# Distance attention with every product in 64x64 quadrants of TensorE, tokens transposed by VectorE and transfers

**Trace summary.** The page is one execution under the profiler, slowest core; times in us unless marked ns, Lnnn a source line. Parts: engine busy times, 40 slices in busy tenths (PEclk is TensorE's granted clock), DMA queues, the critical chain, the costliest instruction groups (busy, mean ns, idle before and its releaser), DMA issues. The chain is left out here.

```text
span 1777.3 us, 43271 instructions; the slowest of 8 cores (1750.3 to 1777.3 us)
## 1 busy us (share of the span) xinstructions
PE 1632.5 (92%) x18328; PEld 927.7 (52%) x18328; DVE 994.7 (56%) x2814; ACT 950.9 (54%) x1300; POOL 557.8 (31%) x431
## 2 busy tenths in 40 slices
PE   3899999999999899999999999999875889987998
PEld 1566666666666534444444444444363245555997
DVE  5466667776775545555555555555433767524554
ACT  1133334434434387777777777777732056644553
POOL 1033354354354553345436344443101001000000
PEclk9788899999999899999999999999976589988999
DMA  6334323433411100510000000000003333000001
GB/s 175 86 89 100 86 79 91 111 88 88 111 38 61 54 25 25 152 25 13 13 13 13 13 19 13 13 13 7 1 1 72 49 56 56 2 1 12 4 4 27
DMA packets 82445, 84.30 MB, mean 47 GB/s; under 512 B 55868, under 2 KB 58172, under 8 KB 80700
## 3 DMA queue, kind: packets, MB, share of 16 engines
q1 hardware_dynamic: 82248, 81.48, 18.2%
HBM read 59.33 MB, written 22.12 MB: 46 GB/s over the span
## 5 line engine op out<-in xcount | busy, mean ns | idle before, releaser
L1266 ACT ACTIVATE b_e<-b_scores,b_k 128x1024 f32<-128x1024 f32 x256 | 271.2, 1110 | 144.3 <-PE b_scores L1164 144.2
L1274 ACT ACTIVATE b_e<-b_e 128x1024 f32<-128x1024 f32 x256 | 256.0, 1055 | 0.0
L1164 PE MATMUL b_scores<-b_y,b_xt 64*128 64x512 f32 x1024 | 254.5, 615 | 1.6 <-DVE b_y L1333 1.3
L1177 PE MATMUL b_attn<-b_e,b_xn 128*64 128x512 f32 x1024 | 247.9, 605 | 0.0
L1037 POOL TENSOR_TENSOR b_sc<-b_sc,b_minus_half 128x8 f32<-128x8 f32 x64 | 105.3, 1645 | 373.8 <-DVE b_sc L1314 373.8
L1164 PEld LDWEIGHTS b_scores<-b_y,b_xt 64*128 64x128 f32 x1024 | 88.0, 186 | 123.2 <-issue 90.0
L2237 DVE TENSOR_REDUCE c_top<-c_rows 128x1 f32<-128x512 f32 (+3 forms) x192 | 102.1, 554 | 49.8 <-PE c_rows L1892 31.4
L2133 ACT ACTIVATE c_p<-c_keys 128x512 f32<-128x512 f32 (+3 forms) x192 | 89.6, 491 | 68.3 <-PE c_keys L1911 43.1
L1177 PEld LDWEIGHTS b_attn<-b_e,b_xn 128*64 128x64 f32 x1024 | 62.0, 136 | 119.3 <-issue 114.1
L335 PE MATMUL a_front<-a_image,a_kern 128*64 128x512 f32 x384 | 97.9, 647 | 6.9 <-DVE a_kern L719 6.9
L2519 DVE COPY w_filt<-w_made 128x512 f32<-128x512 f32 x64 | 66.7, 1051 | 57.7 <-PE w_made L2447 57.7
(11 more groups left out here) (330 smaller groups left out, 3194.2 us busy)
## 6 DMA issues: line engine op xcount, KB each, us to landing
a_land<-x_cf_dram SPq DMA_DIRECT2D x32, 512.0 KB, 7.5
x_scratch<-a_x1w SPq DMA_DIRECT2D x64, 256.0 KB, 2.0
a_xr<-x_half_dram SPq DMA_DIRECT2D x16, 512.0 KB, 9.1
a_xh<-x_scratch SPq DMA_DIRECT2D x128, 64.0 KB, 2.7
b_x2in<-x_scratch SPq DMA_DIRECT2D x32, 256.0 KB, 2.7
r_m_in<-stu_m_dram SPq DMA_DIRECT2D x4, 1024.0 KB, 13.0
bounce_scratch<-c_parts SPq DMA_DIRECT2D x8, 384.0 KB, 4.3
c_qs<-bounce_scratch SPq DMA_DIRECT2D x24, 128.0 KB, 5.0
```

The lines of the kernel that those rows point to most:

```text
L1164: t = pe.matmul(scores[:, kb % 2, h * HT:(h + 1) * HT], xt[h * C:(h + 1) * C, m % 2, kb * P:(kb + 1) * P], y[h * C:(h + 1) * C, m % 2, :], ...
L1177: t = pe.matmul(attn[h * C:(h + 1) * C, m % 2, :], xn[:, m % 3, kb, 0, :], e2[:, kb % 4, h * HT:(h + 1) * HT], start=(kb == 0), stop=(kb = ...
L1266: act.activation(e1[:, kb % 4], scores[:, kb % 2], ACT.Exp, bias=k2[:, m % 2, b, at:at + 1]).then_inc(S["e1"], 1)
L1274: act.activation(e2[:, kb % 4], e1[:, kb % 4], ACT.Exp).then_inc(S["e2"], 1)
```

**Timings so far.**

| | before |
|---|---|
| device time, median of 3 executions | 1760.94 us (1760.27 to 1762.87) |
| span of the profiled execution, slowest of 8 cores | 1777.3 us (cores 1750.3 to 1777.3) |
| PE matmul busy | 1632.5 us, 92% |
| VectorE busy | 994.7 us, 56% |
| ScalarE busy | 950.9 us, 54% |
| GpSimd busy | 557.8 us, 31% |
| scores: the two halves of a key block, both passes (x1024) | 254.5 us |
| weighted sums (x1024) | 247.9 us |
| first and second exponential (x256 each) | 271.2 and 256.0 us |

**Reference program.**

```python
def _L2_attn_ref(inputs, rotation_params, entangle_params, Wq, Wk, Wv):
    rotated = jnp.einsum('bsd,de->bse', inputs, rot)
    entangled = jnp.einsum('bsd,de->bse', inputs, ent)
    Q = jnp.einsum('bsd,ed->bse', rotated, Wq)
    K = jnp.einsum('bsd,ed->bse', entangled, Wk)
    V = jnp.einsum('bsd,ed->bse', inputs, Wv)
    q2 = jnp.sum(Q * Q, axis=-1)
    k2 = jnp.sum(K * K, axis=-1)
    qk = jnp.einsum('bqd,bkd->bqk', Q, K)
    dist2 = q2[:, :, None] + k2[:, None, :] - 2.0 * qk
    scores = jnp.exp(-GAMMA * dist2)
    attn = jax.nn.softmax(scores, axis=-1)
    return jnp.einsum('bqk,bkd->bqd', attn, V)
...
x = x + _L0_conv_ref(_gn(x), ...)
x = x + _L1_conv_ref(_gn(x), ...)
t = _to_tokens(x)
t = t + _L2_attn_ref(_ln_t(t), ...)
t = t + _L2_ffn_ref(_ln_t(t), ...)     # batch statistics over all 32 samples, then a recurrence
t = t + _L3_attn_ref(_ln_t(t), ...)
t = t + _L3_ffn_ref(_ln_t(t), ...)
```

**Patch.** Every product of the attention now uses a 64x64 quadrant of TensorE: rows 0-63 or 64-127 by columns 0-63 or 64-127. A score of a key block is four products instead of two, and so is a weighted sum, whose two row halves go to separate PSUM banks; VectorE copies one bank to SBUF and adds the other. The transposes on TensorE are gone: VectorE transposes 32x32 blocks of the normalised tokens in SBUF, and 16 transfers from SBUF to SBUF put the blocks in their places for each sample, in two copies. The tokens are then in another order within a sample, so the residual is loaded a second time in that order, and the four own samples are stored by 16 transfers instead of 8. The moments and the output values move to the `work` banks. GpSimd writes the normalised tokens once instead of twice. Constant loads for later stages are spread over 11 samples.

```diff
...
+        later["first_turned"]()
...
-                later["first_transposes"]()
             outer(q, 0)
+            outer(q, 1)
             if not c:
                 later["first_norm_products"]()
-            outer(q, 1)
...
-        xn = sb("xn", [P, 3, NT, 2, C])
+        x2res = sb("x2res", [P, 2, NT, C])
+        xn = sb("xn", [P, 3, NT, C])
+        tr = sb("tr", [P, 2, 2, NT * SIDE])
...
-        k2 = sb("k2", [P, 2, 2, P])
+        norms = sb("norms", [P, 2, NT * SIDE])
+        k2 = sb("k2", [P, 2, NT])
...
+        half_sum = sb("half_sum", [P, HT])
...
+    def by_tile(rows, m):
+        return xt[rows, m % 2].rearrange("p (q n) -> p n q", n=NT)
...
+        def load_residual(m):
+            if m < 2:
+                sp.wait_ge(x2_stored[0], 32)
+            sp.dma_start(x2res[:, m % 2], d["x2"][m].rearrange("q (n c) -> (q n) c", c=C).rearrange("(i p) c -> p i c", p=P))\
+                .then_inc(res_loaded[m % 2], 16)
         def store(m):
             sp.wait_ge(S["t3"], m + 1)
-            rows = d["t3"][m].rearrange("(jj j yp x) c -> jj yp j x c", jj=4, yp=2, x=SIDE)
+            rows = d["t3"][m].rearrange("(jj j yp xh x) c -> j xh yp x jj c", jj=4, j=4, yp=2, xh=2)
             for n in range(NT):
-                sp.dma_start(rows[n // 2, n % 2], t3[:, m % 2, n, :]).then_inc(t3_stored[m % 2], 16)
+                for yp in range(2):
+                    sp.dma_start(rows[n // 2, n % 2, yp], t3[yp:P:2, m % 2, n, :]).then_inc(t3_stored[m % 2], 16)
+        def turn(m):
+            sp.wait_ge(S["turned"], m + 1)
+            if m >= 2:
+                sp.wait_ge(S["s"], (m - 1) * KB)
+            for a in range(4):
+                for b in range(2):
+                    for copy in range(2):
+                        at = copy * C + b * SIDE
+                        sp.dma_start(xt[at:at + SIDE, m % 2, a * QT:(a + 1) * QT], tr[a * SIDE:(a + 1) * SIDE, m % 2, b])\
+                            .then_inc(xt_loaded[m % 2], 16)
...
+        def first_turned():
+            for m in range(2):
+                turn(m)
...
         def main():
             for m in range(ALL):
+                if m + 2 < ALL:
+                    turn(m + 2)
                 if m < OWN:
...
-            for r in range(copies):
-                pool.tensor_tensor(out[r], cen[k][:, :, 1:C], scale, ALU.mult).then_inc(S[done], 1)
+            pool.tensor_tensor(out, cen[k][:, :, 1:C], scale, ALU.mult).then_inc(S[done], 1)
...
-        def transposes(m):
-            pe.wait_ge(S["xn0"], 2 * m + 2)
-            if m:
-                pe.wait_ge(S["y_ev"], m)
-            else:
-                pe.wait_ge(S["weights"], 2)
+        def quadrants():
+            return [(slice(r * C, (r + 1) * C), slice(c * C, (c + 1) * C), r, c) for r in range(2) for c in range(2)]
+        def quarter(m, h, j):
+            return xt[j * C:(j + 1) * C, m % 2, (2 * h + j) * QT:(2 * h + j + 1) * QT]
+        def norm_products(m):
+            pe.wait_ge(xt_loaded[m % 2], 16 * TURNS * (m // 2 + 1))
             if m >= 2:
                 pe.wait_ge(S["t3"], m - 1)
-            for n in range(NT):
-                t = pe.transpose(work[:, n // 4, n % 4 * P:(n % 4 + 1) * P],
-                                 xn[:, m % 3, n].rearrange("p r c -> p (r c)"), ident.ap())
-            t.then_inc(S["xn_t"], 1)
-        def quarter(m, h, j):
-            return xt[j * C:(j + 1) * C, m % 2, h * HT + j * QT:h * HT + (j + 1) * QT]
-        def norm_products(m):
-            pe.wait_ge(S["xt_ev"], m + 1)
+            elif m == 0:
+                pe.wait_ge(S["weights"], 2)
+                pe.wait_ge(S["set_up"], 6)
             for h in range(2):
-                for j in range(2):
-                    t = pe.matmul(work[:, j, h * QT:(h + 1) * QT], w_z[j * C:(j + 1) * C, :], quarter(m, h, j), start=True, stop=True)
+                for rows, cols, j, c in quadrants():
+                    t = pe.matmul(work[cols, j, h * QT:(h + 1) * QT], w_z[rows, cols], quarter(m, h, j), start=True, stop=True)
             t.then_inc(S["z"], 1)
         def project(m):
             pe.wait_ge(S["prod"], m + 1)
-            for h in range(2):
-                for j in range(2):
-                    pe.matmul(work[h * C:(h + 1) * C, j, 0:QT], w_y[j * C:(j + 1) * C, :], quarter(m, h, j), start=True, stop=False)
-            for h in range(2):
-                for j in range(2):
-                    rows = slice(j * C, (j + 1) * C)
-                    pe.matmul(work[h * C:(h + 1) * C, j, 0:QT], minus[rows, :], prod[rows, j, h, :], start=False, stop=True)
-            for q in range(P // SIDE):
-                part = slice(q * SIDE, (q + 1) * SIDE)
-                for b in (1, 0):
-                    rows = slice(b * C, (b + 1) * C)
-                    t = pe.matmul(work[part, b, QT:QT + P], minus[rows, 0:SIDE],
-                                  prod[rows, 1 - b].rearrange("p h (n t) -> p (h n) t", n=2)[:, :, part], start=True, stop=True)
+            for rows, cols, j, h in quadrants():
+                pe.matmul(work[cols, j, 0:QT], w_y[rows, :], quarter(m, h, j), start=True, stop=False)
+            for rows, cols, j, h in quadrants():
+                pe.matmul(work[cols, j, 0:QT], minus[rows, 0, :], prod[rows, j, h, :], start=False, stop=True)
+            for rows, cols, b, h in quadrants():
+                t = pe.matmul(work[cols, b, QT:HT].rearrange("p (n t) -> p t n", n=NT), minus[rows, 1 - b, :], prod[rows, 1 - b, h, :],
+                              start=True, stop=True)
             t.then_inc(S["y"], 1)
         def score(m, g):
...
                 if n >= 2:
                     pe.wait_ge(S["e1"], n - 1)
-                for h in range(2):
-                    t = pe.matmul(scores[:, kb % 2, h * HT:(h + 1) * HT], xt[h * C:(h + 1) * C, m % 2, kb * P:(kb + 1) * P],
-                                  y[h * C:(h + 1) * C, m % 2, :], start=True, stop=True)
+                for rows, cols, h, c in quadrants():
+                    t = pe.matmul(scores[cols, kb % 2, h * HT:(h + 1) * HT], by_tile(rows, m)[:, kb, cols],
+                                  y[rows, m % 2, :], start=True, stop=True)
                 t.then_inc(S["s"], 1)
         def weigh(m, g):
             if g == 0 and m == 0:
                 pe.wait_ge(tail_done, ALL)
-            if g == 0 and m >= 2:
-                pe.wait_ge(S["mom_ev"], m - 1)
+            if g == 0 and m:
+                pe.wait_ge(S["ot"], m)
             for kb in (2 * g, 2 * g + 1):
                 pe.wait_ge(S["e2"], m * KB + kb + 1)
-                for h in range(2):
-                    t = pe.matmul(attn[h * C:(h + 1) * C, m % 2, :], xn[:, m % 3, kb, 0, :], e2[:, kb % 4, h * HT:(h + 1) * HT],
+                for rows, cols, a, h in quadrants():
+                    t = pe.matmul(attn[cols, a, :], xn[rows, m % 3, kb, :], e2[rows, kb % 4, h * HT:(h + 1) * HT],
                                   start=(kb == 0), stop=(kb == KB - 1))
                 t.then_inc(S["av"], 1)
         def out_values(m):
             pe.wait_ge(S["ot"], m + 1)
-            for n in (3, 0, 1, 2):
-                out = attn[:, m % 2, n * 2 * CV:(n + 1) * 2 * CV] if n < 3 else work[:, 1, QT:QT + 2 * CV]
-                t = pe.matmul(out, ot[:, n * P:(n + 1) * P], w_v.ap(), start=True, stop=True)
+            if m:
+                pe.wait_ge(S["mom_ev"], m)
+            for k in range(4):
+                for rows, cols, h, c in quadrants():
+                    t = pe.matmul(work[cols, h, k * CV:(k + 1) * CV], ot[rows, k * P + c * C:k * P + (c + 1) * C], w_v[rows, h * CV:(h + 1) * CV], start=True, stop=True)
             t.then_inc(S["o_t"], 1)
         def moments(m):
             pe.wait_ge(S["u"], m + 1)
-            for n in range(NT):
-                t = pe.matmul(attn[n % 2 * C:(n % 2 + 1) * C, m % 2, MOM_AT:MOM_AT + C], u_slot(m)[:, n, :], u_slot(m)[:, n, :],
-                              start=(n < 2), stop=(n >= NT - 2))
+            for n in range(0, NT, 2):
+                for rows, cols, a, odd in quadrants():
+                    t = pe.matmul(work[cols, a, MOM_AT:MOM_AT + C], u_slot(m)[rows, n + odd, :], u_slot(m)[rows, n + odd, :],
+                                  start=(n == 0), stop=(n == NT - 2))
             t.then_inc(S["mom"], 1)
...
         def main():
             score(0, 0)
             for m in range(ALL):
                 more = m + 1 < ALL
                 score(m, 1)
+                weigh(m, 0)
                 if m:
                     out_values(m - 1)
-                weigh(m, 0)
-                if more:
-                    transposes(m + 1)
                 score(m, 2)
+                weigh(m, 1)
                 if more:
                     norm_products(m + 1)
-                weigh(m, 1)
                 score(m, 3)
...
-        def transposed(m):
-            dve.wait_ge(S["xn_t"], m + 1)
```

(121 more changed lines are left out.)

11 lines of the change are left out of this document (5 added, 6 removed).

**Estimate beforehand.** The prediction took TensorE to bound the attention, with 18.5 us a sample instead of 20.66: 1761 - 31 x 2.16 + 6 = 1700 us. It stated 1698 us, range 1670 to 1738.

**Outcome.** New time over old: 1.0072, so slower.

The kernel became slightly slower instead of clearly faster: 1771.74 us (median of four executions; 1769.69 to 1778.63) against 1760.61 us (four executions, 1759.90 to 1762.87), a ratio of 1.0072 with a 95% interval of 1.0049 to 1.0094.

A forecast was written before the change was run, and what follows sets the result against it.

The forecast's parts named there:

- TensorE bounds the sample: Attention: in 300 us TensorE is busy 294.79 us and ScalarE 232.74 us, and a sample takes 20.66 us.
- uniform quadrants: Attention products: 1.77 us instead of 1.92 us for each of eight groups, 1.2 us less a sample.
- 0.48 us group of short products: Doubt about the quadrant gain: four quadrant products of 256 columns took 0.48 us, which scaled to a group is again 1.92 us.
- the forecast's sum for TensorE: TensorE's work per attention sample after removed transposes and shorter products: about 18.0 us.
- the output values and the moments: Small attention products on TensorE: expected to gain about 0.1 us together per sample.
- the loop from the turn over the transfers to the next norm products: Per attention sample, VectorE's turn, 16 transfers and GpSimd's two normalisations ahead of it: about 18 us.
- the issue: Queue's issue of 16 transfers per sample: 0.47 us each, 7.5 us before they land.
- 18.5 us: Forecast time per attention sample: TensorE's work and the transfer loop at about 18 us each, plus 0.5 us for their meeting.
- a fixed 6 us at the start: Start of the attention: the first sample's tokens arrive some 6 us later, added once.
- one time for all samples: Attention: all 31 periods counted alike, each falling by 2.16 us from 20.66 us.
- The strongest way to a slower kernel: Attention: transfers and normalisations make a loop TensorE can't cover, 22 us a sample, 1809 us; chance of slower 0.09.
- Its own sum: Whole kernel: 1761 - 31 x 2.16 + 6 = 1700 us, while the stated prediction was 1698 us.

**Why the forecast was wrong.**

**Main cause.** The gain on TensorE came, and more of it than forecast, and was lost to waits for transfers. In the changed kernel TensorE waited 73.2 us, in 30 of 30 samples, for the tokens that 16 transfers a sample bring. One kernel kept all transfers and only moved the turn (VectorE's transposes, which release the transfers): GpSimd normalised the next tokens before the last sample's outputs, and VectorE turned them before the products instead of behind the projection. The transfers then began some 5 us earlier, the waits fell to 16.4 us, and the kernel took 1701.6 us instead of 1771.7 us. With the transfers left out from the third sample on it took 1678.2 us. The kernel before took 1760.6 us.

**Right: TensorE bounds the sample, and uniform quadrants shorten it.** From the norm products of one sample to those of the next it was 20.67 us before, 17.31 us with the earlier turn and 17.00 us without any transfers, with TensorE busy 295.56 of 300 us. The forecast hoped for 1.77 us for a group of scores or weighted sums instead of 1.92 us. They measured 1.71 to 1.78 us. It doubted this gain because a 0.48 us group of short products, scaled up, gave 1.92 us again. In the changed kernel these groups took 0.43 us each, which scales to 1.72 us, what the long groups took. With the earlier turn the first of them again took 0.48 us, in quadrants like everything around it and behind a wait for VectorE's products, so a change of shape is not what lengthened it there; the cause stays open.

With the earlier turn and the scores alone put back into halves of 64 rows by 128 columns, the time from sample to sample rose from 17.31 to 18.77 us. In that run a load of the scores' weights took 316 ns on average, against 186 ns for the same size in the kernel before, so the 1.46 us can't all be put down to mixed shapes. In the kernel before, the same group of weighted sums took 1.77 us ahead of a group of its own shape and 1.87 us ahead of another. The Trainium skill, "TensorEngine Tiling (Array Packing)", section Key Properties, says that a change of tiling mode drains TensorE; these 0.10 us agree with it.

One term of the forecast's sum for TensorE was mis-sized: it gave the output values and the moments about 0.1 us together, and the output values alone fell from 1.09 to 0.47 us. So the sum of 18.0 us was too high.

**Wrong: the loop from the turn over the transfers to the next norm products was sized at about 18 us, no longer than TensorE's own work.** The time from sample to sample averaged 20.25 us over the 25 that follow the samples with stores, and that loop filled it: in one of them, of 20.46 us, it was 8.1 us to the first issue, 11.07 us of issue and 1.3 us from the last issue to the norm products. The term that failed is the issue. It was priced at 0.47 us by a load of 64 KB from DRAM; these transfers, SBUF to SBUF, 32 KB each, took 0.69 us each, 11.07 us instead of 7.5 us. What the forecast left for everything else in the loop, 10.5 us, was enough: it took 9.4 us. The kernel before had a nearer price, its stores out of SBUF at 0.56 us each:

```profile
711.25 4.51 SPq L994 DMA_DIRECT2D t_scratch<-b_t  x8
```

The forecast's step from 18.5 to 20.25 us makes 43.8 us of the 73.7 us between its time and the measured one. Where the turn lay, behind two normalisations of GpSimd and behind the projection, was taken as given; 5 us earlier, the same 11 us of issue were hidden.

A wait also costs more than its own length: after 3.23 us of it the granted clock averaged 0.60 over 4.3 us, the norm products took 1.61 instead of 1.09 us and the scores' group 3.14 instead of 1.90 us. With 8 transfers instead of 16 the issue took 4.95 to 5.91 us, and the kernel took 1678.7 us, within 0.5 us of the one with none from the third sample on. An issue that is over before the norm products are due costs nothing.

**Wrong: a fixed 6 us at the start.** The first two samples' transfers cost 18.5 us (1659.7 us without any, 1678.2 us with just these). TensorE idled 9.64 us ahead of the first norm products, the granted clock averaged 0.50 over the next 5.2 us (those norm products took 1.98 us, against 1.09 us at the full clock), and the second sample's tokens, issued behind the first's on the same queue, came late too.

**Missed: the samples whose outputs are stored.** The forecast took one time for all samples. Four of them have 16 stores where there were 8, on the queue that also carries the 16 transfers: 10.14 us behind 10.63 us, then two loads, 22.8 us without a pause. These samples took 22.1 to 23.2 us instead of 20.67, and 22.2 to 23.7 us with the earlier turn, where nearly all later ones took 17.31 us. That separates its 1701.6 us from 1678.2 us, for the most part: another order can hide a queue's delay, but not the time that its work takes. With the two samples at the start, the first six periods took 134.0 us instead of the 111.0 us that 18.5 us each would give, another 23.0 us of the miss. The forecast also took all 31 periods of the kernel before as 20.66 us; its first two were 16.22 and 20.09 us, so there was 5 us less to save.

**The strongest way to a slower kernel was named, and it is the one that came,** with its size too large: a loop of transfers and normalisations of 22 us and 1809 us, given a chance of 0.09. The forecast put the loop and TensorE's sum at the same 18 us and allowed 0.5 us for their meeting; with two terms so close, an error of 3.6 us in one decided the outcome. Its own sum gives 1700 us, and the 2 us down to 1698 us have no reason. That 1698 us lies close to the 1701.6 us of the kernel with the earlier turn is luck, in part two errors that cancel: steady samples faster than forecast, start and stores dearer.

**What to carry to other kernels.**

When work moves from a busy engine to transfers, write down the whole loop that comes back to that engine: each issue by the duration of the nearest kind of transfer in the trace, times its count, and where in the engines' programs it may start. Then look first at where it starts: moving one VectorE instruction and one GpSimd block ahead was worth 70 us here, with no work removed. And sum the queue per sample for every kind of sample, since the ones with extra stores have a bound of their own.

**What the runs showed of the hardware.**

- Issuing a transfer took 0.69 us for 32 KB from SBUF to SBUF and 0.63 us for a store of 16 KB, but mostly 0.38 to 0.53 us for a load of 256 KB from DRAM (single ones took 1.2 to 1.7 us behind the stores): the count and the kind of the transfers filled the queue, not their bytes. The median landing of the 32 KB transfers came 1.9 us after issue.
- VectorE's 32x32 transposes took 1.13 us for 128x512 with a strided output, against 0.69 us for a copy of that size out of PSUM.
- A group of 16 short instructions in four quadrants took less time (1.78 us) than the same arithmetic in 8 instructions of twice the width ahead of a group of another shape (1.92 us in the kernel before; 2.04 us with its weights read at a stride).
- Loading 64x128 float32 weights took 186 ns each on average in the kernel before, where they lie in a row, and 316 ns with the earlier turn and the scores in halves of the rows, where they are read with a stride of eight elements. That the stride is the reason was not tested.
